# Second attention: the value products of a quarter in one run of 2, 4, 6 or 8 key tiles instead of runs of two

## What was changed

The table says at which step which tiles of which quarter are multiplied: step: (quarter, first tile, end tile). A quarter's last run keeps its step; its earlier tiles move into it. The waits, the products and the step in which ScalarE empties the bank stay as they are.

```diff
-VALUES_AT = {8: (0, 0, 2), 11: (1, 0, 2), 12: (1, 2, 4), 14: (2, 0, 2), 15: (2, 2, 4), 16: (2, 4, 6),
-             19: (3, 0, 2), 20: (3, 2, 4), 21: (3, 4, 6), 22: (3, 6, 8)}
+VALUES_AT = {8: (0, 0, 2), 12: (1, 0, 4), 16: (2, 0, 6), 22: (3, 0, 8)}
 VALUES_END = {8: 0, 12: 1, 16: 2, 22: 3}
```

## The computation

```python
qkv = hidden_states @ Wqkv
q, c_kv = jnp.split(qkv, [NH * D_QK], axis=-1)
k = (c_kv @ Wk_up).reshape(b, s, NKV, D_QK)
v = (c_kv @ Wv_up).reshape(b, s, NKV, D_V)
...
scores = jnp.einsum('bhqd,bkhd->bhqk', q, k) * scale
scores = jnp.where(causal[None, None], scores, jnp.finfo(scores.dtype).min)
probs = jax.nn.softmax(scores, axis=-1)
out = jnp.einsum('bhqk,bkhd->bqhd', probs, v).reshape(b, s, NH * D_V)
return out @ Wo
```

## Where the time went without the edit

| | |
|---|---|
| time, median of 3 | 2004.51 us (2002.8 to 2010.04) |
| the profiled execution | 1996.8 us, span 1994.7 us |
| TensorE matmuls busy | 1720.2 us, 86% of the span |
| VectorE busy | 1023.4 us, 51% |
| ScalarE busy | 754.3 us, 38% |
| TensorE's share of the chain that ended last | 67% |
| value products (line 1608) | 1280 instructions, 161.5 us busy, first at 898.8 us, last at 1685.0 us |

### Its profile

How to read it: one execution, slowest core, us unless ns; L and a number is a source line. 1 busy time by engine, 2 the same in 40 slices (tenths; PEclk the granted TensorE clock), 3 DMA queues, 4 the chain that set the end, 5 groups by cost and what they waited for, 6 DMA issues and landing times.

```text
span 1994.7 us, 30650 instructions
## 1 busy us (share of the span) xinstructions
PE 1720.2 (86%) x9200; PEld 1119.2 (56%) x9201; DVE 1023.4 (51%) x2093; ACT 754.3 (38%) x1646; POOL 396.2 (20%) x424
## 2 busy tenths in 40 slices
PE   4888888898879899579999989998999997889991
PEld 3544454554567566235666656665666665766660
DVE  6655655665355222656565645654565653542223
ACT  1043333334422233135555544554454553222220
POOL 2000000000005000643332322332232320060006
PEclk9699999999969999679999999999999999699995
DMA  4233321333362222401010111001000101622224
GB/s 125 57 91 85 91 63 44 69 84 90 127 195 75 77 90 89 143 0 34 12 17 12 34 13 17 9 14 33 17 12 12 35 12 14 196 85 77 90 84 129
DMA packets 114528, 127.39 MB, mean 64 GB/s; under 512 B 52908, under 2 KB 98092, under 8 KB 113420
## 3 DMA queue, kind: packets, MB, share of 16 engines
q1 hardware_dynamic: 108268, 109.12, 21.2%
q0 software_dynamic: 6144, 16.79, 2.6%
HBM read 62.54 MB, written 29.49 MB: 46 GB/s over the span
## 4 chain that ended last, share of the span: by engine, by line
PE 67%; DVE 12%; issue 8%; DMA 6%; POOL 5%; SPq 1%; ACT 1%; DVEq 0%; POOLq 0%; ACTq 0%
PE PS L1583 9%; PE PS L1436 8%; PE PS L1608 6%; PE PS L1537 6%; PE PS L1472 6%; PE PS L1595 6%; PE PS L1265 4%; DVE MXP L902 3%; POOL slots L553 3%; PE PS L1301 3%; PE PS L1557 3%; PE PS L1285 3%; PE PS L1346 2%; PE PS L1325 2%; DMA yg<-outs,slot 1%
## 5 line engine op out<-in xcount | busy, mean ns | idle before, releaser
L1146 DVE TENSOR_REDUCE mneg<-PS 128x1 f32<-128x128 f32 (+7 forms) x256 | 191.3, 755 | 147.1 <-PE PS L1586 144.1
L764 ACT ACTIVATE P<-PS,mneg 128x128 f32<-128x128 f32 (+7 forms) x256 | 189.4, 740 | 129.2 <-DVE mneg L1146 126.4
L653 ACT ACTIVATE PT<-PS 128x1024 f32<-128x1024 f32 (+1 forms) x192 | 153.5, 808 | 219.9 <-PE PS L1289 132.1
L902 DVE TENSOR_REDUCE MXP<-PS 128x4 f32<-128x512 f32 x288 | 189.0, 687 | 40.6 <-PE PS L1267 39.1
L1595 PE MATMUL PS<-ident,P 128*128 128x128 f32 x1152 | 177.0, 281 | 37.9 <-DVE PT L1153 30.4
L772 ACT ACTIVATE PT<-PS 128x512 f32<-128x512 f32 (+1 forms) x192 | 104.3, 543 | 204.8 <-PE PS L1595 204.7
L1265 PE MATMUL PS<-KS,QS 128*128 128x512 f32 (+3 forms) x384 | 153.8, 456 | 29.9 <-DVE MXP L902 17.8
L1472 PE MATMUL PS<-W,hT 88*128 (+1 forms) x640 | 170.4, 389 | 2.0 <-issue 0.7
L1583 PE MATMUL PS<-KH,QH 128*128 128x512 f32 (+3 forms) x384 | 158.4, 467 | 7.9 <-issue 7.9
L700 ACT ACTIVATE sg<-PS 128x176 f32<-128x176 f32 x160 | 50.7, 317 | 299.7 <-PE PS L1436 299.7
L1595 PEld LDWEIGHTS PS<-ident,P 128*128 128x128 f32 x1152 | 127.1, 143 | 62.6 <-DVE PT L1153 34.2
(11 more groups left out here) (159 smaller groups left out, 2911.7 us busy)
## 6 DMA issues: line engine op xcount, KB each, us to landing
W<-in_w_dram SPq DMA_DIRECT2D x6, 2816.0 KB
QS<-QKs SPq DMA_DIRECT2D x128, 128.0 KB, 2.4
KS<-QKs SPq DMA_DIRECT2D x128, 128.0 KB, 2.3
xs<-slots SPq DMA_DIRECT2D x96, 128.0 KB, 2.0
outs<-ys SPq DMA_DIRECT2D x96, 128.0 KB, 1.7
NB<-rows SPq DMA_DIRECT2D x128, 64.0 KB, 3.5
slots<-zeros SPq DMA_DIRECT2D x1, 6144.0 KB, 20.3
wqn<-in_wqn_dram SPq DMA_DIRECT2D x5, 512.0 KB, 4.4
```

The lines of the kernel that those rows point to most:

```text
L653: nc.scalar.activation(PT[:, s % 4, :, lo:QC], PS[:, 2 * (s % 2):2 * (s % 2) + 2, lo:QC], ACT.Exp, scale=0.25).then_inc(a0["probs"], 1)
L764: nc.scalar.activation(P1[:, s % 4, 0:unit_width(s)], scored, ACT.Exp, bias=mneg1[:, s % 4:s % 4 + 1], accum_out=sum1[:, j % 2, 2 * h + i: ...
L902: nc.vector.reduce_max(MXP[:, h, 4 * u:4 * u + 4], PS[:, 4 + i % 2, :].rearrange("p (b k) -> p b k", k=P), AXX).then_inc(a0["max_taken"], 1)
L1146: nc.vector.reduce_max(mneg1[:, s % 4:s % 4 + 1], scored, AXX, negate=True).then_inc(a1["maxed"], 1)
```

## Expected

TensorE was taken to set the pace in the second attention. Boundary gains of 0.5 to 1.05 us per pair against a 0.95 us loss gave 2 us gained to 7 us lost over 16 pairs: 2006 us, range 1987 to 2020.

## On the chip

The kernel now needs 0.52% more time.

| | before | after |
|---|---|---|
| median | 2004.36 us (12 runs) | 2014.72 us (12 runs, 2005.78 to 2019.09) |
| ratio | | 1.0052, 95% interval 1.004 to 1.0063 |
| span of the profiled execution | 1994.7 us | 2016.0 us |
| from the first scores of the second attention to the scores of its last unit | 797.3 us | 808.2 us |

The kernel became 0.5% slower, some 10 us. Of the 21 us between the two profiled spans 10.9 us lie in the second attention; 9.0 us were there before its first scores (877.3 against 886.3 us), where nothing was changed, and are put down to the scatter of single executions.

The account below looks back on a forecast made before the run.

Parts of the forecast that it names:

- no change: Whole kernel: time within 0.5% of the kernel before; chance 0.50.
- the sum: Second attention: between 0.1 us gained and 0.45 us lost per pair of heads; over 16 pairs, 2 gained to 7 lost.
- side of slower: Whole kernel: slower than the kernel before by over 0.5%; chance 0.24.
- Boundaries are worth something: Value runs of the second attention: each of six removed run boundaries per pair saves TensorE 0.18 to 0.35 us.
- Nothing else ends last in steps 11, 14 and 15: Steps 11, 14 and 15: only TensorE sets the end, so removed boundaries gain 0.5 to 1.05 us per pair.
- The wait at step 5 keeps its end: Projection of step 5, already waiting 0.32 us for VectorE's third product: starts no earlier without the run of step 21.
- The loss in the steps from 3 to 6: Steps 19 to 22, overlapping the next pair: 0.95 us lost per pair, 0.1 from step 4's wait, 0.85 from step 5.
- The strongest way to the other side: Second attention: VectorE frees the bank earlier, the early loss vanishes, all 96 boundaries pay 0.3 us: 1976 us.

## Review

### Why the prediction was right, and which terms were mis-sized

The forecast was no change clear of half a per cent, 2006 us within 1987 to 2020; measured were 2014.72 us, ratio 1.0052 (1.004 to 1.0063), 10 us slower. The range held, but by its width of 33 us: the sum behind it ran from 2 us gained to 7 us lost, and 10 us lost lies outside that. The ratio stands on the edge of what had been called no change (chance 0.50), and narrowly on the side of slower (chance 0.24).

**The main cause.** The last quarter's value products had stood between the jobs in bank 7, in the time in which VectorE still read that bank for its three rotation products. Joined into one run behind those jobs they no longer cover it: TensorE's waits for the third product rose from 17.2 to 46.0 us, and steps 3 to 6 of a pass grew by 1.58 us. The three kernels that follow ran on another chip, each set against the kernel before there. With the last quarter alone joined the kernel was 1.0% slower (0.53 to 1.47%); with the other two quarters alone joined it was 0.34% faster (0.04 to 0.65%). With six of the eight tiles back in front of the job of step 5, as one run of 2.81 us, the kernel was 0.37% faster than before, by the two ratios 18 us less than the changed kernel. So neither the length of a run nor the joining is the loss, but the place that the products left.

**Boundaries are worth something: right.** The prediction gave a removed run boundary 0.18 to 0.35 us. Steps 14 and 15 lost one run of two tiles each, and became 1.20 us shorter, while the two tiles cost 0.85 us where they went: 0.35 us, the upper end. A run of 32 instructions takes 3.39 us from its start to the next instruction; at 0.43 us a tile (a run of six tiles took 2.81 us, one of two 1.08 us) its seven and a half tiles are 3.2 us, so 0.2 us is fixed cost. The Trainium skill says in "TensorEngine Tiling (Array Packing)", Key Properties, that a change of tiling mode drains TensorE. The trace agrees in part: ahead of the runs in 64 columns that follow a transposition the weight load stood idle for 0.17 us, but ahead of those in steps 3 to 6, which follow the mask product, no such idle shows; behind the latter it stood for 0.38 us in steps 3 to 5. That the drain is what costs the 0.35 us is not shown.

**"Nothing else ends last in steps 11, 14 and 15": right there, wrong one step on.** Steps 11 to 15 gained 2.76 us a pass, and four tiles more in step 16 should have cost 1.71 us of that, which leaves 1.05. Step 16 grew by 2.14 us instead, 0.43 us more than the tiles. TensorE reaches its transposes sooner and waits for their banks 4 and 5 until these are copied out. In the changed kernel, over step 16 (timeline of TensorE, its weight loads, ScalarE, VectorE):

```profile
1240.37 0.60 ACT L771 ACTIVATE PT<-PS 128x512 f32<-128x512 f32 x1 [0.21 <-PE PS L1594]
...
1240.79 0.23 PE L1585 MATMUL PS<-masks,identb 128*128 128x128 bf16 x1
1241.02 0.42 PEld L1594 LDWEIGHTS PS<-ident,P 128*128 128x128 f32 x4
1241.02 1.31 PE L1594 MATMUL PS<-ident,P 128*128 128x128 f32 x8
1241.07 0.55 DVE L1152 COPY PT<-PS 128x384 f32<-128x384 f32 x1
...
1241.67 0.42 PEld L1594 LDWEIGHTS PS<-ident,P 128*128 128x128 f32 x4 [0.23 <-DVE PT L1152]
```

The first four transposes begin when ScalarE's copy of the unit ahead ends (1240.97 us), the second four when VectorE's does (1241.62 us). Neither wait shows as idle of TensorE's matmuls, because the modelled ends of the mask product and of the first transposes cover it; the second shows in the weight loads. The gain was 0.62 us a pass: it fell in the stated 0.5 to 1.05, though this wait had been put at nothing.

**The wait at step 5 keeps its end: right.** It was said that the job of step 5 would start no earlier. On first pairs step 5 took 4.67 us before and after; its run of two tiles turned into 1.16 us of wait.

**The loss in the steps from 3 to 6: mis-sized, 0.95 us said, 1.58 us measured.** This is the step that failed. The prediction had read a slack of 1.6 us between VectorE's third product and the projection of step 4, and so a new wait of 0.8 us. On first pairs it was 1.13 us. The slack had been read in a pass where TensorE ran slow. This view by stretches gives the busy times of TensorE, its weight loads, VectorE, ScalarE and GpSimd, and behind them the granted clock (0.72 in the first line; before):

```profile
1236.00:1242.00 6.00, 5.95 (x23) 3.21 (x25) 2.78 (x5) 1.48 (x5) 1.61 (x2) 0.72 0.03 3
1242.00:1248.00 6.00, 5.68 (x29) 2.75 (x29) 3.67 (x7) 3.36 (x9) 4.14 (x4) 1.00 0.17 22
```

In that pass step 3 took 2.80 us instead of 2.02, which put TensorE later against a VectorE that went at its usual speed. At full clock the third product ended at 1290.36 + 0.69 = 1291.05 us and the projection started at 1292.22 us: slack 1.17 us. In the very pass that had been read the new wait of the changed kernel was 0.70 us, close to the 0.8 said:

```profile
1257.11 1.96 PE L1536 MATMUL PS<-XT,WQ 128*128 128x512 f32 x4 [0.70 <-DVE r L1138]
```

So the wait was read rightly there, and the pass did not stand for the others. A further 0.3 us lie in the two removed runs, taken as worth 2.4 us: step 3 became 1.16 us shorter, and step 4, its wait of 1.13 us set aside, only 0.93.

**The sum.** Predicted were 0.1 us gained to 0.45 us lost per pass. The steps gave 1.58 lost and 0.62 gained, 0.96 us lost in each of 14 passes. The last two passes together gain 3.1 us, for want of jobs in bank 7 and of a pass that follows: 10.4 us lost in all, where the attention grew by 10.9 us and the median by 10 us. The prediction had counted all 16 passes alike. The strongest way to the other side, 1976 us with VectorE freeing the bank earlier, did not come about: VectorE's three products took 2.1 us in both kernels (1288.94 to 1291.05 us before, 1304.97 to 1307.07 us after, in the same pass), so they end a fixed time after the projection.

**What stays open.** The half joined at quarters 1 and 2 gained 7 us where the steps say 12 us; the interval holds both. The changed kernel with VectorE's first two rotation products made into one, so that it lets go of bank 7 0.7 us earlier, gained 15 us on the changed one (by the ratios) where its waits alone promised 26. Late copies of ScalarE took part of it (up to 6.2 us in one wait), and the rest was not separated from the clock.

### What to carry to other kernels

Before moving filler work, list what it covers: a stretch without any wait may be free of it only because that work stands there. Find for each shared buffer the time from its last writer to its last reader, at full clock, and keep that much independent work between the two; join the rest at will. Here the two best of the tried tables both join what lies away from the shared bank; one leaves the last quarter in its runs of two (0.34% faster), the other puts one long run right before the job that waits (0.37% faster). The runs do not tell them apart.

### What the runs showed of the hardware that was not expected

TensorE's granted clock fell right behind waits of 1.76 us (before, at 1236 us, the stretch at 0.72 shown above) and 1.47 us, and the work behind them ran slower. In the changed kernel a projection waited 1.47 us, in a stretch in which the matmuls were busy for 2.53 of 4 us, and then (stretches of the changed kernel):

```profile
1258.00:1262.00 4.00, 2.53 (x11) 1.26 (x9) 2.89 (x6) 2.53 (x8) 3.53 (x4) 1.00 0.23 33
1262.00:1265.00 3.00, 3.00 (x10) 1.51 (x10) 2.41 (x5) 1.09 (x3) 0.82 (x2) 0.54 0.11 6
```

```profile
1261.36 1.15 PE L1533 MATMUL PS<-cT,WKs 64*128 64x512 f32 x2 [1.47 <-DVE r L1138]
...
1264.15 4.20 PE L1607 MATMUL PS<-PT,CA 128*64 128x256 f32 x32
```

The granted clock was 0.54, so nearly all of that stretch at the lower level of 1.2 GHz, and the run of 32 took 4.20 us, against 3.46 us in the pass at 2.4 GHz shown above. It did not follow every such wait: the passes on first pairs waited 1.65 us at full clock throughout. Within the attention, from its first scores to its last output product, the lower level was granted for 51 us before and 65 us after, so it can have cost up to 7 us more, half of the 14. In the three second pairs where the clock fell behind the wait at step 5, steps 3 to 6 grew by 2.7 to 3.2 us, in the other four by 1.0 to 2.0 us. The step medians, in which this has little part, already give 10.4 of the 10.9 us, so its share in the whole is not shown.

A single late transfer held up four engines in a row. On another chip, with only quarters 1 and 2 joined, ScalarE and VectorE stood for several microseconds behind GpSimd, whose next addition (line 579) came only after the one that waited 20.69 us for a transfer of rows:

```profile
1250.02 0.72 POOL L591 TENSOR_TENSOR oN<-oR,NB 128x256 f32<-128x256 f32 x1 [20.69 <-DMA NB<-rows]
...
1251.99 0.63 ACT L755 ACTIVATE KH<-F 128x512 fp32r<-128x512 f32 x1 [5.09 <-POOL F L579]
1252.06 0.69 DVE L1136 TENSOR_TENSOR r<-PS,rope 32x512 f32<-32x512 f32 x1 [4.38 <-POOL F L579]
...
1254.38 2.07 PE L1533 MATMUL PS<-cT,WKs 64*128 64x512 f32 x2 [3.33 <-ACT r L749]
```

TensorE paid 3.33 us for it.
